# Attention with an FP4 feed-forward: norm and keys of both sequences ahead of the loop, queries one iteration ahead

## What was changed

The norm runs over all 32 tiles in the prologue, in 16 batches of two tiles with one chunk slot each (six instead of eight input buffers). The prologue has 24 chunk slots instead of 13, the loop 44 instead of 55. Keys of a sequence are projected with 512 rows as the moving side, their bias added in the eviction, and stored with one DMA; values follow, 128 rows at a time. The second sequence's keys come in the prologue too, behind three halves of the first query groups. In the loop the queries are made an iteration earlier (`q_step`), scores of tile J+1 are issued in iteration J, and the probabilities times values of tile J close iteration J.

```diff
-        LNX, LNB = 8, 6
+        LNX, LNB = 6, 6
...
-            PRO = 13
+            NLN = NJ // 2
+            PRO = 24
             TAIL = 3
-            LN_AT = {0: 4, 2: 5, 4: 6, 6: 7}
-            KV_AT = {10: 0, 11: 1, 12: 2, 13: 3}
-            quota = [1 if J in LN_AT or J in (16, 19, 22, 25, 28) else 2 for J in range(NJ)]
+            quota = [2 if J % 8 in (1, 4, 6) else 1 for J in range(NJ)]
...
+            q_step = lambda J: ((J + 2 + J % 2) // 2, (J + 1) % 2)
...
-                    def kv_group(q, g):
...
+                    def k_blocks(q, b):
+                        if b == 0:
+                            tensor.wait_ge(r_free.h, ring[("t", "k", q, 3)] + 1)
+                        assert use[0] == ring[("k", q, b)]
+                        for a in (2 * b, 2 * b + 1):
                             ps = bank()
                             mm = None
-                            for a in range(4):
...
+                            for k in range(NKC):
+                                mm = tensor.matmul(ps[:], Wkv[:, k, 128 * a:128 * (a + 1)], kxT[:, k, :],
+                                                   start=(k == 0), stop=(k == NKC - 1))
                             mm.then_inc(r_full.h, 1)
...
+                    for q in range(NSEQ):
+                        for g in range(4):
+                            turn_piece(kpiece(q, g))
+                        for b in range(4):
+                            k_blocks(q, b)
+                        for g in range(4):
+                            v_rows(q, g)
+                        if q == 0:
+                            for j in range(4):
+                                turn_piece(qpiece(j))
+                            tensor.wait_ge(wqld.h, 16 * NKC)
+                            q_half(0, 0)
+                            q_half(0, 1)
+                            q_half(1, 0)
+                            turn_piece(qpiece(4))
                     tensor.wait_ge(wpld.h, 16 * (NKC + 1))
+                    scores(0, 0)
+                    scores(0, 1)
                     for J in range(NJ + 2):
-                        if J < NJ:
-                            scores(J, 0)
-                        if 0 <= J - 1 < NJ:
-                            pv(J - 1, 0)
...
+                        if J + 5 < NJ:
+                            turn_piece(qpiece(J + 5))
                         if 0 <= J - 2 < NJ:
                             proj(J - 2, 0)
                             proj(J - 2, 1)
...
+                        if J + 1 < NJ:
+                            scores(J + 1, 0)
+                        if q_step(J)[0] < NJ // 2:
+                            q_half(*q_step(J))
+                        if J + 1 < NJ:
+                            scores(J + 1, 1)
                         if 1 <= J <= NJ:
                             turn_at(J - 1)
+                        if J < NJ:
+                            pv(J, 0)
+                            pv(J, 1)
...
-                    for b in range(4):
+                    for b in range(NLN):
                         ln_sqrt(b)
-                        for t in range(4 * b, 4 * b + 4):
-                            ln_apply(t)
+                        ln_apply(2 * b)
+                        ln_apply(2 * b + 1)
                         w_pass(b)
+                        if b in (9, 10):
+                            piece_evac(kpiece(0, 2 * b - 18))
+                            piece_evac(kpiece(0, 2 * b - 17))
+                        if b in (11, 12):
+                            k_evac(0, 2 * b - 22)
+                            k_evac(0, 2 * b - 21)
+                        if b in (13, 14):
+                            v_evac(0, 2 * b - 26)
+                            v_evac(0, 2 * b - 25)
+                    for j in range(4):
+                        piece_evac(qpiece(j))
+                    for c in range(NLN, PRO):
                         w_pass(c)
+                        if c == 16:
+                            q_evac(0, 0)
+                            q_evac(0, 1)
+                        if c == 17:
+                            q_evac(1, 0)
+                            piece_evac(qpiece(4))
+                        if c in (18, 19):
+                            piece_evac(kpiece(1, 2 * c - 36))
+                            piece_evac(kpiece(1, 2 * c - 35))
+                        if c in (20, 21):
+                            k_evac(1, 2 * c - 40)
+                            k_evac(1, 2 * c - 39)
+                        if c in (22, 23):
+                            v_evac(1, 2 * c - 44)
+                            v_evac(1, 2 * c - 43)
...
-                    for b in range(4):
+                    for b in range(NLN):
                         ln_stats(b)
                         ln_shift(b)
                         slot(b)
-                    for c in range(4, PRO):
+                    for c in range(NLN, PRO):
                         slot(c)
```

More of the change, by code:

```diff
@@ L88, in build_nc @@
         Wkv = early[:, 0:NKC * 2 * D].rearrange("p (k n) -> p k n", n=2 * D)
-        kxT = [early[:, 16384 + 1024 * i:16384 + 1024 * (i + 1)].rearrange("p (k t) -> p k t", t=128) for i in range(2)]
+        kxT = early[:, 16384:20480].rearrange("p (k t) -> p k t", t=512)
         normed = wgqT[:].rearrange("p k n -> p (k n)")
@@ L108, in build_nc @@
             ident = g1sb("ident", [128, 128], BF16)
-            bqc = g1sb("bqc", [128, 8], F32)
-            bqkv_bf = g1sb("bqkv_bf", [1, I3], BF16)
+            bqk = g1sb("bqk", [128, 16], F32)
+            bv_bf = g1sb("bv_bf", [1, D], BF16)
             bproj_bf = g1sb("bproj_bf", [1, D], BF16)
@@ L141, in build_nc @@
             rowf = g1sb("rowf", [128, 2], F32)
[L142 to L145, removed]
+            lst = g1sb("lst", [128, 2, 12], F32)
+            lmv = g1sb("lmv", [128, 2, 2], F32)
+            lve = g1sb("lve", [128, 2], F32)
+            liv = [g1sb(f"liv{i}", [128, 2], F32) for i in range(2)]
             psR = [g1ps(f"psR{i}", [128, 512], F32) for i in range(3)]
@@ L170, in build_nc @@
             tail_slots = list(range(NCH + 1 - TAIL, NCH + 1))
+            q_step = lambda J: ((J + 2 + J % 2) // 2, (J + 1) % 2)
             HCH = [(0, 6), (6, 6), (12, 4)]
[L177 to L180, removed]
+            kv_keys = lambda q: [("t", "k", q, g) for g in range(4)] + [("k", q, b) for b in range(4)] + \
+                                [("v", q, g) for g in range(4)]
+            q_keys = [("t", "q", 0, j) for j in range(4)] + [("q", 0, 0), ("q", 0, 1), ("q", 1, 0), ("t", "q", 0, 4)]
+            order = kv_keys(0) + q_keys + kv_keys(1)
             for J in range(NJ + 2):
-                if J + 4 < NJ:
-                    order.append(("t", "q", (J + 4) // NT, (J + 4) % NT))
+                if J + 5 < NJ:
+                    order.append(("t", "q", (J + 5) // NT, (J + 5) % NT))
                 if J >= 2:
                     order.append(("p", J - 2))
[L186 to L189, removed]
+                if q_step(J)[0] < NJ // 2:
+                    order.append(("q",) + q_step(J))
                 if 1 <= J <= NJ:
@@ L195, in build_nc @@
                 ring[key] = taken
-                taken += {"t": 1, "kv": 4, "q": 2, "p": 2, "a": 1}[key[0]]
+                taken += {"t": 1, "k": 2, "v": 2, "q": 2, "p": 2, "a": 1}[key[0]]
             pieces = [key for key in order if key[0] == "t"]
@@ L243, in w_store @@
                                 sync.wait_ge(xst[i].h, n)
+                            sync.wait_ge(kvst.h, 16 * 5 * NSEQ)
                         if c == FIRST_UP:
-                            sync.wait_ge(r_full.h, ring[("kv", 1, 3)] + 4)
+                            sync.wait_ge(r_full.h, ring[("v", 1, 3)] + 2)
                         sync.dma_start_transpose(out=wdst, in_=wcl[c % 2][:, 0:cw]).then_inc(wt[c % 2].h, 16)
@@ L260, in _ @@
                     sync.dma_start(out=ident[:], in_=ident_in[:, :]).then_inc(cld.h, 16)
-                    sync.dma_start(out=bqc[:], in_=bq_cols[:, :]).then_inc(cld.h, 16)
-                    for t in range(8):
+                    sync.dma_start(out=bqk[:], in_=bqk_cols[:, :]).then_inc(cld.h, 16)
+                    for t in range(6):
                         x_load(t)
-                    for b in range(4):
-                        for t in range(8 + 4 * b, 12 + 4 * b):
+                    for b in range(NLN):
+                        for t in range(6 + 2 * b, min(8 + 2 * b, NJ)):
                             x_load(t)
-                        w_store(b)
-                    for c in range(4, PRO - 1):
+                        if b >= 1:
+                            w_store(b - 1)
+                    for c in range(NLN - 1, PRO - 1):
                         w_store(c)
                     for J in range(NJ):
-                        if J in (2, 4):
-                            for t in range(20 + 2 * J, 24 + 2 * J):
-                                x_load(t)
```

(105 more changed lines are left out.)

30 lines of the change are left out of this document (7 added, 23 removed).

## What the kernel has to compute

```python
xn = layernorm(x)                                   # x: 16 x 2048 x 1024
q, k, v = split(xn @ Wqkv + bqkv)                   # 16 heads of 64
# blocks of 64 queries; a block's queries and its 64 keys are rows
# picked by the mapping (keys: every 4th position of a segment of 256)
s = (q[mapped rows] * 64 ** -0.5) @ k[picked].T     # masked beyond the sequence
e = exp(s - max(s)); o = (e @ v[picked]) / (1e-6 + sum(e))
attn = o @ Wproj + bproj

def fp4_linear(x, w):                               # blocks of 16 along the row
    return quant_dequant(x) @ quant_dequant(w).T    # scale = max|.| / 6, E2M1 grid
h = silu(fp4_linear(xn, w_gate)) * fp4_linear(xn, w_up)    # 1024 -> 2816
out = x + attn + fp4_linear(h, w_down)                     # 2816 -> 1024
```

## The kernel as it stood

| | us |
|---|---|
| median of 3 runs (1744.47 to 1749.79) | 1744.72 |
| the profiled execution | 1745.09 |
| its span, slowest of 8 cores (1732.4 to 1743.5) | 1743.5 |
| TensorE busy (81%) | 1408.3 |
| VectorE busy (81%) | 1411.8 |
| ScalarE busy (54%) | 940.8 |
| first feed-forward matmul | 816 |

### One profiled run, no edit

How to read it: one execution, slowest core, us unless ns; L and a number is a source line. 1 busy time by engine, 2 the same in 40 slices (tenths; PEclk the granted TensorE clock), 3 DMA queues, 4 the chain that set the end, 5 groups by cost and what they waited for, 6 DMA issues and landing times.

```text
span 1743.5 us, 28274 instructions; the slowest of 8 cores (1732.4 to 1743.5 us)
## 1 busy us (share of the span) xinstructions
PE 1408.3 (81%) x9299; PEld 760.0 (44%) x9424; DVE 1411.8 (81%) x2029; ACT 940.8 (54%) x1603; POOL 193.6 (11%) x202
## 2 busy tenths in 40 slices
PE   0037557677887777764999999999999999999997
PEld 0024334445555544531444444444444444444443
DVE  2642478887579888894999999999999999999986
ACT  0422368886567767763645454555555555555442
POOL 1100312221233232200000000000000000000000
PEclk9996668899999888877999999999999999999999
DMA  9952646655568877679444544545454545454443
GB/s 206 276 181 79 143 153 214 214 170 146 140 172 181 167 162 175 161 158 190 90 110 96 118 109 106 113 102 118 103 120 105 122 93 122 94 120 97 105 100 86
DMA packets 257458, 240.41 MB, mean 138 GB/s; under 512 B 204002, under 2 KB 207074, under 8 KB 257314
## 3 DMA queue, kind: packets, MB, share of 16 engines
q1 hardware_dynamic: 217634, 120.69, 30.3%
q0 software_dynamic: 17056, 52.85, 15.3%
q10 hardware_dynamic: 22624, 65.05, 11.9%
HBM read 145.97 MB, written 52.20 MB: 114 GB/s over the span
## 4 chain that ended last, share of the span: by engine, by line
PE 52%; issue 1%; DVE 0%; DMA 0%; DVEq 0%; ACT 0%; SPq 0%; ACTq 0%
PE psG L920 18%; PE psV L927 17%; PE psD L942 17%; DMA hqT<-wc 0%; DVE wc L1046 0%; DVE sg L1017 0%; DVE wc L1044 0%; DVE pp L994 0%; DVEq L858 0%; ACT su L978 0%; DVE hsc L1029 0%; DVE mg L1025 0%; DVE rs L1035 0%; DVE sg L1041 0%; DVE wc L1038 0%
## 5 line engine op out<-in xcount | busy, mean ns | idle before, releaser
L920 PE MATMUL psG<-wgqT,xqT 128*128 128x512 bf16 x1535 | 337.0, 362 | 20.9 <-PEq L226 20.7
L927 PE MATMUL psV<-wuqT,xqT 128*128 128x512 bf16 (+1 forms) x1493 | 330.4, 361 | 2.3
L942 PE MATMUL psD<-wdqT,hqT 128*128 128x512 bf16 x1366 | 311.0, 381 | 7.9 <-DMA hqT<-wc 5.7
L407 PE MATMUL psR<-wdqT 128*128 128x256 bf16 x1024 | 154.9, 324 | 97.8 <-ACT wdqT L552 76.3
L920 PEld LDWEIGHTS psG<-wgqT,xqT 128*128 128x128 bf16 x1536 | 150.6, 98 | 182.1 <-issue 22.6
L927 PEld LDWEIGHTS psV<-wuqT,xqT 128*128 128x128 bf16 x1536 | 150.5, 98 | 154.6 <-issue 1.1
L942 PEld LDWEIGHTS psD<-wdqT,hqT 128*128 128x128 bf16 x1408 | 138.2, 98 | 167.5 <-issue 9.6
L974 ACT ACTIVATE sg<-psG 128x512 f32<-128x512 f32 (+1 forms) x192 | 107.3, 559 | 168.0 <-PE psG L920 167.9
L978 ACT COPY su<-psV 128x512 f32<-128x512 f32 (+1 forms) x192 | 105.5, 549 | 166.5 <-PE psV L927 166.5
L407 PEld LDWEIGHTS psR<-wdqT 128*128 128x128 bf16 x1024 | 116.0, 116 | 136.4 <-issue 106.9
L956 ACT ACTIVATE ki<-sg 128x1408 int16<-128x1408 f32 x64 | 87.8, 1372 | 95.6 <-DVE sg L1041 95.6
(11 more groups left out here) (103 smaller groups left out, 2078.9 us busy)
## 6 DMA issues: line engine op xcount, KB each, us to landing
wgqT<-xin SPq DMA_DIRECT2D x32, 512.0 KB, 16.8
partial_dram<-po ACTq DMA_DIRECT2D x32, 512.0 KB, 3.9
pp<-partial_dram SPq DMA_DIRECT2D x32, 512.0 KB, 4.0
pp<-xin POOLq DMA_DIRECT2D x32, 512.0 KB, 5.6
out<-pp SPq DMA_DIRECT2D x32, 512.0 KB, 5.3
xb<-xin SPq DMA_DIRECT2D x30, 512.0 KB, 4.8
wrow<-wg ACTq DMA_DIRECT2D x22, 512.0 KB
wrow<-wu ACTq DMA_DIRECT2D x22, 512.0 KB
```

Source lines behind the costliest of these rows:

```text
L407: mm = tensor.matmul(ps[:, 256 * a:256 * (a + 1)], Wq[:, k, 128 * (2 * b + a):128 * (2 * b + a + 1)], src[:, k, :], start=(k == 0), stop=( ...
L920: m = tensor.matmul(psG[g % 3][:, 0:iw], xqT[t % 2][:, k, :], wgqT[:, k, HU * half + i0:HU * half + i0 + iw], start=(k == 0), stop=(k == N ...
L927: m = tensor.matmul(psV[g % 3][:, 0:iw], xqT[t % 2][:, k, :], wuqT[:, k, HU * half + i0:HU * half + i0 + iw], start=(k == 0), stop=(k == N ...
L942: m = tensor.matmul(psD[oc][:], hqT[u % 3][:, k, :], wdqT[:, HB * half + k, 512 * oc:512 * (oc + 1)], start=(half == 0 and k == 0), stop=( ...
```

## A guess before measuring

The prediction took VectorE to bound the attention loop. A loop start near 295 us plus 443 us put the last scores at 738 us instead of 766; with the rest unchanged, saving 28 us gave 1718 us, between 1692 and 1754.

## On the chip

Change in run time: -4.1%.

The changed kernel takes 1674.63 us (median; 1670.9 to 1676.65), 0.959 of the time of before (95% interval 0.9565 to 0.9616). In some executions the cores of one die take longer at a lower granted clock; all times compared here are of executions without that, and figures of single cores come from a die that shows none of it. Windows of the changed kernel by stage: us, busy (instructions) of PE, PEld, DVE, ACT, POOL, then PEclk, DMA share, GB/s. The first row answers to the first of the earlier trace rows, the last to its last.

A forecast was written before the change was run, and what follows sets the result against it.

The forecast's parts named there:

- 14.3 us an iteration, 443 us for the loop: Attention loop: with fewer chunks and scores one ahead, 14.3 us an iteration instead of 15.9, 31 of them 443 us.
- The work term: Attention loop: from 1.72 to 1.38 chunks an iteration takes 2 us off the 13.5 us of VectorE work.
- VectorE bounds the loop: Attention loop before the feed-forward part: VectorE bounds it, busy 243 of 286 us between 480 and 766 us.
- A slot costs about 6 us: Weight chunks: one costs VectorE about 6 us, estimated from three widest operations of 1.2 us each and six shorter ones.
- The norm phase moves 49 MB in about 203 us: Prologue: the norm with both sequences and sixteen chunks moves some 49 MB at 243 GB/s, about 203 us.
- Some 90 us more behind it, start near 295 us: Prologue behind the norm: eight chunks, three query halves and second keys, paced by TensorE, 90 us; loop starts 64 us later.
- The four key iterations of the kernel before: Early loop before the change: counted only among 13 iterations of 19.2 us each, also carrying normalization and second keys.
- The other side: Slow TensorE clock behind the norm, loop start 315 us, 15.3 us an iteration: 1768 us; slower by over 0.3%: 0.20.
- the last scores: End of the attention loop: last scores at 295 + 443 = 738 us instead of 766, saving 28 us.

## Afterwards

### Why the prediction was wrong in size

The forecast was 1718 us, between 1692 and 1754, and faster; the kernel took 1674.6 us, faster and below that range.

**Main cause.** VectorE is the busiest engine of the attention part, its work there hardly changes (566 us before, 573 us after), and the change takes away about 80 us of its waiting: on the mean of four cores it was idle for 134.5 us before the loop and 98.9 us in it, and is now for 94.8 and 55.8 us; the kernel went from 1744.6 to 1674.6 us. Half comes from moving norm, keys and chunks into the prologue: with that and the old loop order the kernel took 1711.2 us. The other half comes from the loop order, but only on top of that: alone, in the kernel before, it made 1759.0 us, 11 us slower. Most of this half is one swap on ScalarE, the gathered query piece evicted ahead of the exponentials: alone, on the kernel with the moved work and the old order, it gave 1685.8 us, 25 us less.

In what follows a slot is VectorE's work on one weight chunk, and a light iteration is one with one slot in place of two.

- *The step that failed: 14.3 us an iteration, 443 us for the loop.* The loop took 411.7 us, 13.3 us an iteration, 31 us less. The forecast took 2 us of VectorE work off a mean of 15.9 us, 13.5 of them work, and wrote 14.3. The work term was right: 11.5 us an iteration (355.6 us in 31), as 13.5 less 2. The waiting was mis-sized: 2.8 us an iteration in the forecast, more than the 2.4 us of before and with no row for it; 1.8 us measured (56 us in 31). In an iteration with two slots the waits are hidden; in a light one they count. A light one took 14.1 us on the mean in the old order and 11.6 us in the new one, for 9.5 us of VectorE work. So 14.3 is nearly what the old order gives with the moved work (14.6 measured).
- *Where the light iterations' time was.* ScalarE evicted the gathered query piece behind the exponentials; the ring of three PSUM banks (matmul output buffers) kept TensorE's query projection waiting for it, 71 us in the loop with the moved work and the old order, and the next scores came late. The row was in the profile before the change (below): the query projection idle for 76.3 us until ScalarE's copy. The forecast did not use it; TensorE was not the bound, but it stood on the way of VectorE's next input. Nor did the forecast name the swap, whose lines are not among those of the diff shown above.

```profile
L407 PE MATMUL psR<-wdqT 128*128 128x256 bf16 x1024 | 154.9, 324 | 97.8 <-ACT wdqT L552 76.3
```

- *What the rest of the new order gives.* The step from 1685.8 to 1674.6 us, 11 us, goes with the rest: scores and queries made a tile earlier. Putting the scores alone back in their old place cost 7 us with overlapping intervals (light iterations 12.4 us), so how the 11 us divide is not shown.
- *VectorE bounds the loop.* Right for an iteration with two slots: it took 15.9 to 16.1 us on the mean in the changed kernel and with the old order, 15.3 of them VectorE work. In a light one it does not hold, as above.
- *A slot costs about 6 us.* Right: 5.8 us, the difference of VectorE's busy time between an iteration with two slots and one with one.
- *The norm phase moves 49 MB in about 203 us.* Nearly right: the first 213 us moved 233 GB/s, 49.6 MB, at a DMA share of 0.85.
- *Some 90 us more behind it, start near 295 us.* The 90 us had no row and were too large: the stretch took 67 us and the loop started at 280 us, another 15 us of the miss. That TensorE paces it was right in the main: with the eight slots taken out of it the stretch still took 59 us with VectorE wholly idle, TensorE busy for 42.5 us and waiting 14.0 us for gathered rows. So the slots were nearly free there; put back into the loop they cost 24 us. The 512-wide keys are not the reason: 128 wide, the loop started only 5 us later.
- *The four key iterations of the kernel before.* They took 26.2 us each where others with two slots took 16, about 41 us of waiting in all. The prediction counted them in the mean of the early iterations but did not price them. With the new order alone they took 29.7 us each, and 53 us of VectorE's waiting for ScalarE, behind the evictions of keys and values, stood in them: that is 14 us lost, against 7 us gained in its five late light iterations. With the moved work and the old order they are gone and VectorE's idle time in the loop is still 94 us: the light iterations that take their place wait 4.6 us each.
- *The other side.* A start at 315 us and 15.3 us an iteration did not come: with the work moved the loop started at 285 us at the latest, and no tested order took more than 14.6 us on the mean.

Both misses have the same sign, and together they are the 46 us by which the last scores came earlier than forecast (691 us, not 738).

### What to carry to other kernels

Split the busiest engine's time into work and waits, stage by stage and iteration by iteration. A change that lightens an iteration makes waits count that a full one hid, so two changes can gain much together though one of them harms alone (here 11 us). Where an engine works through its program in order, as ScalarE does here, put a short eviction that frees a ring slot ahead of a long batch, even if the engine that waits for it is not the bound. Work that only shares a stage with another engine's bound costs little there: here eight slots beside the projection of keys, 35.5 us of VectorE work for 8 us.

### What the runs showed of the hardware

A wait of TensorE can cost twice. In one iteration of the changed kernel with the old loop order put back, it stood for 6.45 us, and its 32 projection matmuls then took 6.46 us at a granted clock of 0.54, near the 1.2 GHz level; three iterations earlier the same 32 took 3.65 us at 1.00, the 2.4 GHz level (windows; first the earlier one, then the wait and the slow one):

```profile
457.60:462.60 5.00, 4.08 (x34) 3.15 (x33) 4.62 (x11) 4.34 (x8) 1.97 (x2) 1.00 0.69 190
499.70:506.10 6.40, 0.00 (x0) 0.02 (x1) 5.11 (x10) 5.37 (x19) 1.71 (x2) 0.65 1.01 230
506.10:512.40 6.30, 6.29 (x32) 4.47 (x33) 3.11 (x8) 3.80 (x6) 0.00 (x0) 0.54 0.78 199
```

That is 2.8 us more on the way to the next scores, and the granted clock fell while TensorE stood idle, not under load. The Trainium skill, page "TensorE: Matmul & The Clock Gate", section "Wait — 56ns, not 53.3ns?", gives the spacing of matmuls as columns divided by 1.2 GHz when cold, and by 2.4 GHz plus about 2.5 ns when warm. By it 256 columns are an estimated 213 and 109 ns; the trace has 6.46 / 32 = 202 ns and 3.65 / 32 = 114 ns, and so agrees to about 5%.
